# State-space stage of a fused transformer block: x made with features in the rows, convolved from PSUM, with decay tiles of one sequence's width

### What is the reference?

```python
def mamba2(x, in_proj_w, conv_w, conv_b, dt_bias, A_log, Dp, ssm_norm_w, out_proj_w):
    zxbcdt = x @ in_proj_w.T                       # 512 -> 1024 (z) + 1152 (xBC) + 16 (dt)
    z, xBC, dt = jnp.split(zxbcdt, [D_INNER, D_INNER + CONV_DIM], axis=-1)
    xBC = lax.conv_general_dilated(xBC.transpose(0, 2, 1), conv_w[:, None, :], (1,),
                                   [(D_CONV - 1, 0)], feature_group_count=CONV_DIM)   # causal, 4 taps
    xBC = silu((xBC + conv_b[None, :, None]).transpose(0, 2, 1))
    xs, Bm, Cm = jnp.split(xBC, [D_INNER, D_INNER + D_STATE], axis=-1)
    dt = jax.nn.softplus(dt + dt_bias)
    A = -jnp.exp(A_log)
    xh = xs.reshape(Bsz, L, NHEADS, HEADDIM)       # 16 heads of 64
    def step(h, inp):
        dt_t, x_t, B_t, C_t = inp
        h = h * jnp.exp(dt_t * A)[:, :, None, None] + dt_t[:, :, None, None] * x_t[..., None] * B_t[:, None, None, :]
        return (h, jnp.einsum('bhpn,bn->bhp', h, C_t))
    ...
    y = ys.transpose(1, 0, 2, 3) + Dp[None, None, :, None] * xh
    y = rmsnorm(y.reshape(Bsz, L, D_INNER) * silu(z), ssm_norm_w)
    return y @ out_proj_w.T
```

### What was edited?

The x projection is made as weights times tokens, straight from the unsplit ring chunks in full precision, so that its features lie in the rows, in four pairs of 128-feature groups, each pair in a PSUM bank of its own. B and C come from one product with 128 rows. ScalarE writes tap 3 plus the bias into `cacc`, and VectorE adds the three other taps from PSUM; the padded tile, the copies into it and the eight transposes of x are gone. Only the z half of the weights is split. `wdec` and `dec` are 64 columns wide for each head, and `mdec`, set to zero beforehand, takes the two diagonal blocks of each head. The formula for softplus is shorter. The B-C product comes ahead of z, the transposes back come between the halves of z, and z's silu is done in two halves. Four small loads bring the taps of B and C.

```diff
 
-CONV = ((DS, XC, CC, 5), (P, 0, 4, 3), (P, 4, XC, 4))
+BC_BANK = 5
+X_BANKS = (3, 4, 0, 5)
 
 
...
-            dts = sb("dts", [P, 8, MH], scope=scope)
-            wdec = sb("wdec", [P, MH, T], scope=scope)
-            dec = sb("dec", [P, MH, T], scope=scope)
+            wdec = sb("wdec", [P, MH, S], scope=scope)
+            dec = sb("dec", [P, MH, S], scope=scope)
+            mdec = sb("mdec", [P, MH, T], scope=scope)
...
+        def conv_w(c, k):
+
+            w = V_TAP + c * TAPS + k if k < TAPS else V_CB + c
+            return bc_w[:, k:k + 1] if c == XC else vec[:, w:w + 1]
...
+            for c in range(2):
+                rows_ = slice(c * DS, (c + 1) * DS)
+                t0 = V_TAP + (XC + c) * TAPS
+                load(bc_w[rows_, 0:TAPS], vecs[0:DS, t0:t0 + TAPS], L["bc"])
+                load(bc_w[rows_, TAPS:TAPS + 2], vecs[0:DS, V_CB + XC + c:V_CB + XC + c + 2], L["bc"])
...
-            select(later[:], ALU.is_gt, 0.0, 0, [[-1, P]], 1).then_inc(s_const, 1)
...
             select(tri[:, S:T], ALU.is_ge, 0.0, -S, [[0, S]], 1).then_inc(s_const, 1)
+            select(later[:, 0:S], ALU.is_ge, 0.0, S - 1, [[0, S]], -1).then_inc(s_const, 1)
...
-            for n, (k, half) in enumerate(IN_HIGHS[:6]):
-                pool.wait_ge(H["in"], n + 1)
+            pool.wait_ge(co_ready, 2 * XKV)
+            nc.gpsimd.memset(mdec[:], 0.0).then_inc(M["blank"], 1)
+            for k in range(2, KD):
+                pool.wait_ge(H["in"], k + 1)
                 for q in range(2):
-                    part = slice(half * DI + q * 512, half * DI + (q + 1) * 512)
+                    part = slice(q * 512, (q + 1) * 512)
                     nc.gpsimd.tensor_tensor(ring_low[:, C_IN + k, part], ring[:, C_IN + k, part],
                                             high[:, k, part].bitcast(F32), ALU.subtract).then_inc(LO["in"], 1)
 
@@ -635,86 +646,89 @@
             keep_warm(12, PS[:, 1, :])
             to_features(PS[:, 7, :], nrm, norm_ready, 2)
             keep_warm(4, PS[:, 1, :])
-            pe.wait_ge(nT_full, 2)
             pe.wait_ge(L["vec"], 16)
 
             w0 = [V_BCDT + k * BCDT for k in range(KD)]
             for k in range(KD):
+                if k % 2 == 0:
+                    pe.wait_ge(nT_full, 1 + k // 2)
                 i = mm(PS[:, 6, 0:MH], nT[:, k, :], vec[:, w0[k] + 2 * DS:w0[k] + BCDT], start=(k == 0), stop=(k == KD - 1))
             i.then_inc(M["dt"], 1)
-            for n in range(2):
+            for k in range(KD):
+                i = mm(PS[:, BC_BANK, 0:P], vec[:, w0[k]:w0[k] + 2 * DS], nT[:, k, :], start=(k == 0), stop=(k == KD - 1))
+            i.then_inc(M["bcT"], 1)
+
+            def m_x(p):
+
+                if p == 0:
+                    for k in range(KD):
+                        wait_chunk(pe, C_IN + k, 0)
+                if X_BANKS[p] == 0:
+                    pe.wait_ge(xt_ready, 1)
+                if X_BANKS[p] == BC_BANK:
+                    pe.wait_ge(M["conv"], 1)
+                for c in range(2):
+                    for k in range(KD):
+                        f = DI + (2 * p + c) * P
+                        i = mm(PS[:, X_BANKS[p], c * P:(c + 1) * P], ring[:, C_IN + k, f:f + P], nT[:, k, :],
+                               start=(k == 0), stop=(k == KD - 1))
+                i.then_inc(M["xT"], 1)
+
+            def m_decay(n):
+
+                if n == 0:
+                    pe.wait_ge(s_const, 3)
+                pe.wait_ge(M["wdec"], n + 1)
+                mm(PS[:, 7 - n, :], later[:], wdec[:, n * 8:(n + 1) * 8, :], start=True, stop=True).then_inc(M["dsum"], 1)
+
+            def m_z(n):
+                if n == 1:
+                    pe.wait_ge(M["gm"], 1)
                 for k in range(KD):
-                    i = mm(PS[0:DS, 5, n * P:(n + 1) * P], vec[:, w0[k] + n * DS:w0[k] + (n + 1) * DS], nT[:, k, :],
-                           start=(k == 0), stop=(k == KD - 1))
-            i.then_inc(M["bcT"], 1)
-
-            def m_x(half):
-
-                for n, k in enumerate(IN_ORDER):
-                    if half == 0:
-                        pe.wait_ge(LO["in"], 2 * n + 2)
-                        pe.wait_ge(nT_ready, 8)
-                    i = mm3(PS[:, 3 + half, :], nT_(k), chunk_part(C_IN + k, DI + half * 512, DI + (half + 1) * 512),
-                            start=(n == 0), stop=(n == KD - 1))
-                i.then_inc(M["xm"], 1)
-
-            def m_xT(half):
-
-                pe.wait_ge(M["xc"], half + 1)
-                for c in range(4):
-                    f = half * 4 + c
-                    i = nc.tensor.transpose(PS[:, 3 + half, c * P:(c + 1) * P], y_sb[:, f * P:(f + 1) * P], ident[:])
-                i.then_inc(M["xT"], 1)
-
-            def m_decay(n):
-
-                if n == 0:
-                    pe.wait_ge(M["wdec"], 1)
-                if n >= 2:
-                    pe.wait_ge(M["decay"], n - 1)
-                mm(PS[:, 6 + n % 2, :], later[:], wdec[:, n * 4:(n + 1) * 4, :], start=True, stop=True).then_inc(M["dsum"], 1)
-
-            m_x(0)
-            m_x(1)
-            m_xT(0)
-            m_xT(1)
-            m_decay(0)
-            m_decay(1)
-
-            def m_z(n):
-                for k in range(KD) if n else IN_ORDER:
                     if n == 0:
-                        pe.wait_ge(LO["in"], 12)
+                        if k == 0:
+                            pe.wait_ge(nT_ready, 8)
                         if k < 2:
                             pe.wait_ge(LO["in1"], k + 1)
+                        else:
+                            pe.wait_ge(LO["in"], 2 * (k - 1))
                     i = mm3(PS[:, 1 + n, :], nT_(k), chunk_part(C_IN + k, n * 512, (n + 1) * 512),
-                            start=(k == (0 if n else IN_ORDER[0])), stop=(k == (KD - 1 if n else IN_ORDER[-1])))
+                            start=(k == 0), stop=(k == KD - 1))
                     if n:
                         i.then_inc(ring_used, 1)
-
-            m_z(0)
-            m_decay(2)
-            m_decay(3)
-            m_z(1)
-
-            pe.wait_ge(M["bcact"], 1)
-            mm(PS[:, 5, 0:P], cact[0:DS, XC, :], cact[0:DS, XC + 1, :], start=True, stop=True).then_inc(M["g"], 1)
-
-            for n in range(2):
-                pe.wait_ge(M["cact"], n + 1)
+                if n == 0:
+                    i.then_inc(M["z"], 1)
+
+            def m_tokens(n):
+
+                pe.wait_ge(M["cact"], 2 * n + 2)
                 for c in range(4):
                     i = nc.tensor.transpose(PS[:, 3 + n, c * P:(c + 1) * P], cact[:, n * 4 + c, :], ident[:])
                 i.then_inc(M["xtok"], 1)
 
-            pe.wait_ge(xt_ready, 1)
-            keep_warm(6, ACC)
+            m_x(0)
+            m_x(1)
+            m_decay(0)
+            m_decay(1)
+            m_x(2)
+            m_x(3)
+            pe.wait_ge(M["bcact"], 1)
+            mm(PS[:, 2, 0:P], cact[0:DS, XC, :], cact[0:DS, XC + 1, :], start=True, stop=True).then_inc(M["g"], 1)
+            m_z(0)
+            m_tokens(0)
+            m_tokens(1)
+            m_z(1)
             for h in range(MH):
+                if h == 0:
+                    pe.wait_ge(M["mdec"], 2)
+                if h == 8:
+                    pe.wait_ge(M["mdec"], 4)
                 if h % 8 == 0:
-                    pe.wait_ge(M["mdec"], h // 8 + 1)
-                i = mm(PS[:, 6 + h // 8, (h % 8) * HP:(h % 8 + 1) * HP], dec[:, h, :], xdt[:, h, :], start=True, stop=True)
+                    pe.wait_ge(M["xdt"], h // 8 + 1)
+                i = mm(PS[:, 6 + h // 8, (h % 8) * HP:(h % 8 + 1) * HP], mdec[:, h, :], xdt[:, h, :], start=True, stop=True)
...
@@ -1029,13 +1043,10 @@
                 k = slice(half * 2, half * 2 + width)
                 nc.scalar.copy(nTh[:, k], src[:, k]).then_inc(H["nT"], 1)
 
-            def in_high(n):
-
-                k, half = IN_HIGHS[n]
-                part = slice(half * DI, (half + 1) * DI)
-                if half:
-                    wait_chunk(act, C_IN + k, 0)
-                nc.scalar.copy(high[:, k, part], ring[:, C_IN + k, part]).then_inc(H["in"], 1)
+            def in_high(k):
+
+                wait_chunk(act, C_IN + k, 0)
+                nc.scalar.copy(high[:, k, 0:DI], ring[:, C_IN + k, 0:DI]).then_inc(H["in"], 1)
...
@@ -1145,57 +1156,65 @@
             in_high(0)
             x_pT_high(XKV - 1, 1)
             in_high(1)
+            x_coT_high(XKV - 1, 0)
             in_high(2)
-            x_coT_high(XKV - 1, 0)
+            x_coT_high(XKV - 1, 1)
             in_high(3)
-            x_coT_high(XKV - 1, 1)
-            in_high(4)
+            act.wait_ge(L["row"], 16)
+            act.wait_ge(M["expA"], 1)
+            act_fn(dts[:, 0, :], dts[:, 0, :], ACT.Exp).then_inc(M["A"], 1)
             x_oT_high(XKV - 1)
-            in_high(5)
-            in_high(6)
 
 
             root(2, rs[:, 1:2], moments[:, 1:2], scale=1.0 + MIX_EPS, bias=epsc[:, 2:3])
```

(200 more changed lines are left out.)

3 lines of the change are left out of this document (removed).

### What did one profiled run look like?

How to read it: one execution, slowest core, us unless ns; L and a number is a source line. 1 busy time by engine, 2 the same in 40 slices (tenths; PEclk the granted TensorE clock), 3 DMA queues, 4 the chain that set the end, 5 groups by cost and what they waited for, 6 DMA issues and landing times.

```text
span 634.5 us, 9374 instructions
## 1 busy us (share of the span) xinstructions
PE 619.7 (98%) x3218; PEld 505.4 (80%) x3218; DVE 515.5 (81%) x732; ACT 423.7 (67%) x555; POOL 20.6 (3%) x31
## 2 busy tenths in 40 slices
PE   8899999999999999999999999999999999999997
PEld 7789999998876788888888888676656788888886
DVE  5756676565688899999999997788776899999996
ACT  4735544546574788888888886456464778878774
POOL 2000000003600000000000000000001000000000
PEclk9989999999999999999999999999999999999999
DMA  8552222201934599999999999675643899999990
GB/s 328 231 249 83 83 83 83 75 7 43 381 112 171 216 350 363 352 349 360 353 351 354 359 352 347 259 269 190 212 166 130 303 355 359 367 353 378 352 364 29
DMA packets 26341, 160.52 MB, mean 253 GB/s; under 512 B 3024, under 2 KB 3152, under 8 KB 10448
## 3 DMA queue, kind: packets, MB, share of 16 engines
q1 hardware_dynamic: 26320, 160.24, 67.8%
HBM read 159.97 MB, written 0.26 MB: 253 GB/s over the span
## 4 chain that ended last, share of the span: by engine, by line
PE 88%; DVE 6%; ACT 3%; issue 2%; DMA 1%; SPq 0%; DVEq 0%; ACTq 0%
PE PS L440 23%; PE PS L442 23%; PE PS L441 22%; PE PS L882 3%; PE PS L780 2%; PE PS L526 2%; PE PS L819 2%; PE PS L461 2%; DMA cT<-in_ctxT 1%; DVE ring_low L1396 1%; PE PS L728 1%; PE PS L953 1%; PE PS L855 1%; ACT high L1009 1%; PE PS L543 1%
## 5 line engine op out<-in xcount | busy, mean ns | idle before, releaser
L1396 DVE TENSOR_TENSOR ring_low<-ring,high 128x2048 fp32r<-128x2048 f32 (+1 forms) x139 | 279.8, 2014 | 3.2 <-ACT high L1009 3.1
L1009 ACT CAST high<-ring 128x2048 fp32r<-128x2048 f32 (+1 forms) x137 | 232.7, 1702 | 12.4 <-PE PS L442 5.5
L440 PE MATMUL PS<-high,nTl 128*128 128x512 f32 x304 | 125.9, 414 | 0.4 <-DVE ring_low L1396 0.4
L442 PE MATMUL PS<-ring_low,nTh 128*128 128x512 f32 x304 | 119.3, 392 | 0.0
L441 PE MATMUL PS<-high,nTh 128*128 128x512 f32 x304 | 118.8, 391 | 0.0
L440 PE MATMUL PS<-high,hTl 128*128 128x512 f32 x182 | 71.1, 390 | 0.0
L442 PE MATMUL PS<-ring_low,hTh 128*128 128x512 f32 x182 | 71.0, 390 | 0.0
L441 PE MATMUL PS<-high,hTh 128*128 128x512 f32 x182 | 70.8, 389 | 0.0
L442 PEld LDWEIGHTS PS<-ring_low,nTh 128*128 128x128 f32 x304 | 57.0, 188 | 12.8
L440 PEld LDWEIGHTS PS<-high,nTl 128*128 128x128 f32 x304 | 57.2, 188 | 10.9 <-issue 0.6
L441 PEld LDWEIGHTS PS<-high,nTh 128*128 128x128 f32 x304 | 57.4, 189 | 10.5 <-issue 0.5
(11 more groups left out here) (274 smaller groups left out, 1016.7 us busy)
## 6 DMA issues: line engine op xcount, KB each, us to landing
ring<-in_w SPq DMA_DIRECT2D x64, 1024.0 KB, 4.8
ring<-in_gu SPq DMA_DIRECT2D x33, 1024.0 KB, 6.9
ring<-in_dn SPq DMA_DIRECT2D x33, 512.0 KB, 6.8
ring<-in_wq SPq DMA_DIRECT2D x8, 1024.0 KB, 4.9
ring<-in_wo SPq DMA_DIRECT2D x8, 1024.0 KB, 4.8
qk_sb<-in_qk SPq DMA_DIRECT2D x8, 640.0 KB, 3.9
vo_sb<-in_vo SPq DMA_DIRECT2D x8, 640.0 KB, 3.9
ring<-in_in_w SPq DMA_DIRECT2D x4, 1024.0 KB, 8.9
```

The lines of the kernel that those rows point to most:

```text
L440: mm(dst, sl, mh, start=start, stop=False, **kw)
L442: return mm(dst, sh, ml, start=False, stop=stop, **kw)
L1009: nc.scalar.copy(high[:, c % HIGHS, 0:n], ring[:, c % SLOTS, 0:n]).then_inc(hi_ready, 1)
L1396: return V.tensor_tensor(dst, src, hi.bitcast(F32), ALU.subtract)
```

### How long did it take before?

| What | Value |
|---|---|
| median of 3 runs | 637.34 us |
| the profiled execution's own time | 636.23 us |
| its span in the trace | 634.5 us |
| TensorE busy over the span | 619.7 us (98%) |
| VectorE, ScalarE, GpSimd busy | 515.5, 423.7, 20.6 us |
| 168 to 188 us (x, z, decays): TensorE, VectorE, ScalarE busy | 19.73, 17.07, 13.25 us of 20 |
| 188 to 208 us (y, output projection): the same | 19.38, 18.03, 10.82 us of 20 |
| 208 to 398 us (experts): TensorE busy, DMA share, rate | 189.96 us of 190, 0.92, 345 GB/s |
| granted TensorE clock from 168 us to the end | 1.00 |

### Did it help?

Change in run time: +0.41%.

The changed kernel took 639.06 us, the median of seven runs (637.65 to 640.06), beside 637.17 us for the kernel before in its own seven (635.11 to 637.55): a ratio of 1.0041, with a 95% interval of 1.0028 to 1.0053. The change made the kernel slower by 0.4%, where I had forecast 632.5 us.

The account below looks back on a forecast made before the run. The state-space stage was taken as bound by TensorE, then from 187 us by VectorE: 4.3 us earlier at y, then 6.0 us instead of 6.7 to the output projection, in all 4.9 us, giving 632.5 us, range 630.8 to 634.6.

Parts of the forecast that it names:

- The sum for the stage: State-space stage: TensorE's work up to the first y product and VectorE's behind it shorten by 4.9 us in all.
- y's products 4.3 us earlier: TensorE's sum up to the first y product ends near 185.7 us instead of 190.07.
- The x projection in full precision: State-space stage, TensorE: 32 full-precision products take 7.5 us, where split passes took 5.6 and transposes some 1.3.
- the decays: State-space stage, TensorE: two products instead of four, 1.7 us for 3.4.
- z: State-space stage, TensorE: the z products take 5.6 us, as before.
- the earlier end of dt: Start of the stage: dt can start on the first half of nT and ends near 168.6 us instead of 169.13.
- VectorE keeps up: State-space stage: VectorE's res and gm end near 181.5 to 182 us, just before TensorE wants the last transposes.
- The tap additions out of PSUM: VectorE in the state-space stage: 27 additions at 0.29 us each, 7.8 us; reading PSUM costs no more.
- my strongest way to a slower kernel: Chained tap additions from PSUM take 0.5 us, VectorE runs 6 us later, about 638.8 us; slower had chance 0.04.
- my smaller doubt: Experts' stage: its DMA is already 92% busy and gives back some of an earlier start.
- What this stage saves reaches the end: The experts' stage behind the state-space stage is TensorE-bound, so the saving, in all 4.9 us, reaches the end.

Follow-up runs that it names:

- the realigned kernel: The changed kernel with `bc_w` widened from 24 to 128 bytes in each partition, so that nTh and the tiles behind start at multiples of 256: 638.38 us, ratio 1.003.

### Why was the prediction wrong?

**The main cause.** The changed kernel took 639.06 us where I had forecast 632.5, and the main reason lies behind the state-space stage, from the first experts' product to the end, where no instruction was changed. The change put three small tiles (32, 256 and 512 bytes in each partition) in front of nTh and nTl and took out one of 5,376 bytes behind them and ahead of hTh and hTl. These four hold the stationary operands (those of the weight loads) of the split products, in which each operand is a rounded high part or its rest: nTh and nTl of the tokens, hTh and hTl of the hidden values. They had stood 128 bytes past a multiple of 256 and now stood 160 past one. The split products of 512 columns follow each other more slowly with their stationary tile there: every 233.1 ns instead of 226.8 with hTh, every 232.2 instead of 228.8 with nTh. From the first experts' product to the end the same 1938 TensorE records took 432.50 us instead of 426.76, which is 5.74 us lost and more than the state-space stage had gained. Three comparisons show it. The kernel before with an unused 24-byte tile in front of them, and not one instruction changed, took 641.36 us beside 635.58 (432.45 us in that stretch). The changed kernel with all four at their old addresses took 632.94 us beside 635.68, a ratio of 0.995 instead of 1.0041 (426.63 us). The kernel before with these tiles moved by 256 bytes took 426.73 us in that stretch, and with them moved by 128 bytes 432.49.

**The sum for the stage: right.** I had forecast that the state-space stage gains 4.9 us: y's products 4.3 us earlier, and 0.7 us less from there to the output projection (these add up to 5.0). From the first dt product it gained 4.85 us (34.76 for 39.61): 4.20 up to the first y product, 0.65 behind it. From the transposes ahead of dt, which take in that dt starts on half of its tokens, it gained 5.0 us (36.10 for 41.12). The single terms nearly held too. The x projection in full precision took 7.2 us (3.57 and 3.67 between starts) where I had 7.5, the decays 1.7 us as forecast, z 5.8 us for 5.6, and the earlier end of dt brought 0.34 us of the 0.53 forecast.

**VectorE keeps up: right.** The tap additions out of PSUM took 0.30 us each, by 3.65 us for 12, where I had 0.29. The feared 0.5 us, my strongest way to a slower kernel, did not come; that its price of 638.8 us lies close to the measured 639.06 is chance. TensorE had no idle stretch between the dt products and the output projection worth naming. The experts' stage did not lose its gain to the DMA either, my smaller doubt: with the four tiles at their old addresses it took 426.63 us from an earlier start (203.57 us), beside 426.76 in the kernel before.

**"What this stage saves reaches the end": the step that failed.** I argued that the experts' stage behind is bound by TensorE, and took its length as given. It is bound by TensorE, but its length was not given: it grew from 426.76 to 432.50 us, because the edit of the tile list moved the operands of some 1,400 products, nTh and nTl up by 800 bytes, hTh and hTl down by 4,576. A mean difference of some 3 ns behind each product with nTh or nTl and 6 ns behind each with hTh or hTl was enough. I had read the diff of the tile list for what it stores, not for where it puts what comes behind.

**A stretch left out.** I had counted nothing ahead of the dt products. There the changed kernel has VectorE clamp `A_log` and copy the two halves of the small triangle just when GpSimd blanks `mdec`. The copies of 64x64 took 1.35 and 1.21 us, each until GpSimd's instruction of the moment was over (159.46 and 160.7 us), and TensorE waited 1.63 us for the result that VectorE makes behind them (the low part of a split context tile). With the three ahead of the blanking the copies took 0.18 and 0.19 us. On the changed kernel with these tiles at multiples of 256 bytes this took the median from 638.38 to 636.12 us, and on that with the old addresses from 632.94 to 631.57; between executions of like granted clock it is 1.2 to 2.0 us. The Trainium skill ("SBUF — State Buffer", section "SBUF: two separate sides") says that VectorE and GpSimd share a port pair as an exclusive lock, held for a whole instruction, while the other blocks. The trace agrees for the copies and the clamp, whose sources and results lie in SBUF. It agrees for a low part of 128x1024 too, both ways round: where it started while an instruction of GpSimd's was running, it took 1.62 us (twice) and 2.06 us instead of 1.22. Where it started at the end of one and ahead of the next (the changed kernel with the tiles at multiples of 256, and with the old addresses) it took 1.21 and 1.22 us, and GpSimd's next took 2.26 and 2.28 us instead of 1.27.

**The books.** In the traces the changed kernel is 1.81 us behind at its first dt product (169.94 for 168.13), gains 4.85 in the stage and loses 5.74 from there on: 2.7 in all, the 637.2 for 634.5 us of the spans. The 1.81 is the wait of 1.63 and a small rest. Each trace also has a stretch of 3.4 us at half the granted clock (1.2 instead of 2.4 GHz), the one before at 32.7 us and the one after at 161.6 us, right behind the wait, so I take them to cancel; no run separates them. With both causes taken out the kernel took 631.57 us beside 635.68, 4.1 us less, and 5.6 us less than the six executions of the kernel before with a like granted clock (median 637.16 us). The forecast of 4.9 us was in effect one of that kernel.

### What carries over to other kernels?

When a diff adds, drops or resizes a tile in SBUF, list the start addresses of the tiles behind it, the stationary operands of the hot matmuls above all, and time the new program with those addresses held fixed (new tiles last, or in the hole that an old one leaves) before its instructions are judged. A stretch with the same instructions, the same granted clock and no new idle time that still takes longer is the sign: compare the distance from start to start of one kind of product in both traces. And keep SBUF-to-SBUF copies and clamps of VectorE, however small, away from GpSimd's long instructions where TensorE waits for what stands behind them.

### What did the runs show of the hardware that was not expected?

- The place of the stationary tile changes the pace of a split product of 512 columns. At 128 bytes past a multiple of 256 the next product follows one with hTh after 226.8 ns; at 160 past one it takes 233.1, 233.3 and 232.6 ns (three traces), at 0 it takes 232.9, 231.8 and 232.9. The moving tiles of these products, `high` and the ring, always started 128 past a multiple of 256, so whether the residue itself or its distance from that of the moving tile counts is open for them; no run moved the ring.
- The score products of attention (512 columns, stationary `qph`) slowed down at 160 past a multiple of 256 (232.6 ns for 228.7 behind the first one with `qph`), but less at 0 (230.2, 230.3 and 231.2 ns in three traces). So the place 0 does not cost every split product of 512 columns as much.
- In the 256-column products of attention the distance between the two tiles plays a part, and with the other sign. Where stationary nTl and moving `qkh` had moved alike or not at all, the next product followed after 119.7 to 119.9 ns (nine traces); where `qkh` alone stood 32 bytes further on, after 116.4 ns. The context products, whose stationary tile lies in the unmoved ring, took 119.2 to 119.3 ns with their moving tile `cxl` at 128 past a multiple of 256 and 117.3 to 117.7 ns with it at 160 or at 0. Why is open.
- The weight loads of the split products lasted 188 ns at the median in both kernels. The Trainium skill ("TensorE: Matmul & The Clock Gate", section "Step-by-step: what each phase is for") says that TensorE has two independent SBUF read ports and that loading the next weights takes no read bandwidth from the running product. No run here tells by which path the place of the weights slows the products.
- The two halves of that effect are of unlike size: 6.3 ns behind the first product with hTh, 3.4 ns behind the first one with nTh. Why is open.
- A 3.4 us stretch at half the granted clock comes in some executions and not in others of one program. The changed kernel at the old places took 631.87 to 632.51 us in the five runs with a mean clock of 0.999 or more and 633.36 to 634.34 in the five with 0.997. In the two traces that were set side by side it began within 0.6 us of the end of a TensorE wait (2.04 us before, 1.63 us after); the wait of 1.63 us in the realigned kernel's trace was not followed by one.
